# One pool of four PSUM banks for turned attention weights and for side jobs, and buffers of turned weights in sets of four

## What was changed

The buffers become 20, in 5 sets of four: a head takes one free set, and after each product `pv(G, kt)` the four buffers that it read (one of each head) become a set again, by a table worked out when the program is built. The three banks `ps_t` and the bank `ps_m` become one pool of four: a second table goes through the steps and gives each step's transposes, and then each side job, the bank that is expected to be free first (a copy's bank two steps after its step, a job's three after its last). The user then waits for the former user of that bank, a copy or a job. No computation changes. The jobs at the two edges of the attention keep banks of their own.

```diff
--- before.py
+++ after.py
@@ -38,7 +38,7 @@
 BATCH_STEPS = 64
 QK_RING = 3
 SP_RING = 13
-PT_RING = 22
+PT_SETS = 5
 LAG = 7
 PV_AT, PV_EVERY = 5, 4
 BY_VECTOR = (1, 3, 6, 8, 12, 14)
@@ -107,9 +107,11 @@
         j.n = n
         done[j.engine] += 1
         j.done = done[j.engine]
+        if j.bank is None and not j.edge:
+            continue
         if j.bank is None:
-            j.bank = 1 + edges % 2 if j.edge else 0
-            edges += j.edge
+            j.bank = 1 + edges % 2
+            edges += 1
         j.before = held.get(j.bank)
         held[j.bank] = j
     return jobs
@@ -210,7 +212,7 @@
         va = [va0, sb("va1", [P, QT, H, 32], F32, att)]
         sp = [sb(f"sp{i}", [P, S], F32, att) for i in range(SP_RING)]
         mn = sb("mn", [P, SP_RING], F32, att)
-        pt = [sb(f"pt{i}", [P, S], F32, att) for i in range(PT_RING)]
+        pt = [sb(f"pt{i}", [P, S], F32, att) for i in range(4 * PT_SETS)]
 
         att.close()
 
@@ -444,9 +446,15 @@
         for s in range(LAG, UNITS + LAG):
             act_before.append(act_before[-1] + by_act(s))
 
-        def products_of(n):
-
-            return 4 * (n // 16) + n % 4 + 1
+        pt_place, pt_free_at = {}, {}
+        free_sets = [(list(range(4 * i, 4 * i + 4)), 0) for i in range(PT_SETS)]
+        for G in range(4 * B):
+            for h in range(4):
+                places, products = free_sets.pop(0)
+                for kt in range(4):
+                    pt_place[16 * G + 4 * h + kt], pt_free_at[16 * G + 4 * h + kt] = places[kt], products
+            for kt in range(4):
+                free_sets.append(([pt_place[16 * G + 4 * h + kt] for h in range(4)], 4 * G + kt + 1))
 
         def wait_moved(eng, s):
 
@@ -456,6 +464,27 @@
             if n - act_before[n]:
                 eng.wait_ge(s_evd, n - act_before[n])
 
+        def wait_emptied(eng, user):
+
+            if isinstance(user, Job):
+                eng.wait_ge(s_done[user.engine], user.done)
+            elif user is not None:
+                wait_moved(eng, user)
+
+        turn_bank, turn_before = {}, {}
+        first_user = {j.bank: j for j in jobs if j.bank is not None and j.step < 0}
+        shared_banks = [(-1 - i, (ps_t[2], ps_t[1], ps_t[0], ps_m)[i], first_user.get((5, 4, 3, 0)[i])) for i in range(4)]
+        for s in range(FIRST, LAST):
+            if LAG <= s < UNITS + LAG:
+                shared_banks.sort(key=lambda entry: entry[0])
+                _, turn_bank[s], turn_before[s] = shared_banks[0]
+                shared_banks[0] = (s + 2, turn_bank[s], s)
+            for j in jobs:
+                if j.bank is None and j.first == s:
+                    shared_banks.sort(key=lambda entry: entry[0])
+                    _, j.place, j.before = shared_banks[0]
+                    shared_banks[0] = (j.step + 3, j.place, j)
+
         def wait_job(eng, *key):
 
             j = job[key]
@@ -477,7 +506,7 @@
                      for t in (sp[SP_RING - 4], sp[SP_RING - 3])]
 
         def bank(j):
-            return (ps_m, ps_s[0], ps_s[1], ps_t[0], ps_t[1], ps_t[2], ps_u)[j.bank]
+            return j.place if j.bank is None else (ps_m, ps_s[0], ps_s[1], ps_t[0], ps_t[1], ps_t[2], ps_u)[j.bank]
 
         block = ctx.enter_context(nc.Block())
 
@@ -796,9 +825,9 @@
             def move_pt(s):
                 act.wait_ge(s_tr, s - LAG + 1)
                 n = s - LAG
-                if n >= PT_RING:
-                    act.wait_ge(s_pv, products_of(n - PT_RING))
-                act.activation(pt[n % PT_RING][:, :], ps_t[s % 3][:, :], ACT.Copy).then_inc(s_eva, 1)
+                if pt_free_at[n]:
+                    act.wait_ge(s_pv, pt_free_at[n])
+                act.activation(pt[pt_place[n]][:, :], turn_bank[s][:, :], ACT.Copy).then_inc(s_eva, 1)
 
             def empty(j):
                 act.wait_ge(s_m, j.n + 1)
@@ -971,9 +1000,9 @@
             def move_pt(s):
                 dve.wait_ge(s_tr, s - LAG + 1)
                 n = s - LAG
-                if n >= PT_RING:
-                    dve.wait_ge(s_pv, products_of(n - PT_RING))
-                dve.tensor_copy(pt[n % PT_RING][:, :], ps_t[s % 3][:, :]).then_inc(s_evd, 1)
+                if pt_free_at[n]:
+                    dve.wait_ge(s_pv, pt_free_at[n])
+                dve.tensor_copy(pt[pt_place[n]][:, :], turn_bank[s][:, :]).then_inc(s_evd, 1)
 
             def statistics(n, b, t):
                 if n == 1:
@@ -1318,10 +1347,9 @@
                 h, kt = (s - LAG) // 4, (s - LAG) % 4
                 if kt == 0:
                     pe.wait_ge(s_exp, 4 * h + 4)
-                if s - 3 >= LAG:
-                    wait_moved(pe, s - 3)
+                wait_emptied(pe, turn_before[s])
                 for qt in range(QT):
-                    i = pe.transpose(ps_t[s % 3][:, P * qt:P * qt + P], sp[(4 * h + qt) % SP_RING][:, P * kt:P * kt + P], ident[:, :])
+                    i = pe.transpose(turn_bank[s][:, P * qt:P * qt + P], sp[(4 * h + qt) % SP_RING][:, P * kt:P * kt + P], ident[:, :])
                 i.then_inc(s_tr, 1)
 
             def pv(G, kt):
@@ -1332,14 +1360,14 @@
                 wait_moved(pe, 4 * (4 * G + 3) + LAG + kt)
                 b, g = G // 4, G % 4
                 for j in range(4):
-                    i = pe.matmul(ps_u[32 * j:32 * j + 32, :], va[b % 2][:, kt, 4 * g + j, :], pt[(16 * G + 4 * j + kt) % PT_RING][:, :],
+                    i = pe.matmul(ps_u[32 * j:32 * j + 32, :], va[b % 2][:, kt, 4 * g + j, :], pt[pt_place[16 * G + 4 * j + kt]][:, :],
                                   start=(kt == 0), stop=(kt == 3))
                 i.then_inc(s_pv, 1)
 
             def fill(j, s):
                 m, b, i = bank(j), j.b, j.i
-                if j.before and s == j.first:
-                    pe.wait_ge(s_done[j.before.engine], j.before.done)
+                if s == j.first:
+                    wait_emptied(pe, j.before)
                 if j.kind == "xT" and b == 0:
                     if i:
                         return
```

## The computation

```python
scores = einsum('bhqd,bhkd->bhqk', Q, K) / sqrt(D) + adj      # Q from layernorm(x), K and V from ctx
scores = where(mask == 0, -inf, scores)
weights = softmax(scores)
out = einsum('bhqk,bhkd->bhqd', weights, V)                   # -> [4, 512, 256]
x = x + out @ Wo.T + bo
x = x + experts(layernorm(x))                                 # top-k routing, 16 experts, shared expert
```

## Baseline

| what | value |
|---|---|
| median of 3 runs | 745.03 us (744.7 to 745.23) |
| the profiled execution's own time | 744.35 us |
| its span from the first to the last instruction | 742.3 us |
| mean granted TensorE clock | 0.994 |
| busy: TensorE matmul, VectorE, ScalarE, GpSimd | 705.8, 600.6, 488.9, 241.9 us |
| copies of turned weights by ScalarE (L801) | 160, 94.9 us busy |
| copies of turned weights by VectorE (L976) | 96, 65.9 us busy |
| transposes (L1324) | 1024 matmul records, 155.7 us busy |

### Profiler output for the unedited kernel

How to read it: one execution, slowest core, us unless ns; L and a number is a source line. 1 busy time by engine, 2 the same in 40 slices (tenths; PEclk the granted TensorE clock), 3 DMA queues, 4 the chain that set the end, 5 groups by cost and what they waited for, 6 DMA issues and landing times.

```text
span 742.3 us, 14887 instructions
## 1 busy us (share of the span) xinstructions
PE 705.8 (95%) x5234; PEld 561.1 (76%) x5234; DVE 600.6 (81%) x1432; ACT 488.9 (66%) x828; POOL 241.9 (33%) x235
## 2 busy tenths in 40 slices
PE   7999999999999999999899997999999999999994
PEld 4555666656566656556577787999999999999994
DVE  4987988899789887985789729888888888888752
ACT  3688887878787898894421117666666666666641
POOL 7419606270354600024101211333333333333323
PEclk9999999999999999999999999999999999999998
DMA  7683555342451324000600147777777776677622
GB/s 256 195 221 109 151 154 127 83 125 55 136 154 45 93 45 128 30 1 1 199 29 1 44 144 226 210 205 204 207 205 207 203 205 198 198 198 201 168 43 28
DMA packets 78380, 100.80 MB, mean 136 GB/s; under 512 B 5744, under 2 KB 55280, under 8 KB 78320
## 3 DMA queue, kind: packets, MB, share of 16 engines
q1 hardware_dynamic: 72176, 91.65, 41.6%
q0 software_dynamic: 6144, 8.39, 6.5%
HBM read 82.20 MB, written 17.83 MB: 135 GB/s over the span
## 4 chain that ended last, share of the span: by engine, by line
PE 74%; DVE 12%; ACT 6%; issue 5%; POOL 1%; DMA 1%; DVEq 0%; ACTq 0%; SPq 0%; POOLq 0%
PE ps_t L1324 11%; PE ps_u L1335 7%; PE ps_t L1414 7%; PE ps_t L1415 7%; PE ps_t L1416 7%; PE ps_s L1306 5%; PE ps_s L1529 4%; PE ps_s L1528 4%; PE ps_s L1530 4%; PE ps_m L1368 3%; ACT sp L794 3%; PE ps_u L1415 2%; PE ps_u L1416 2%; PE ps_u L1414 2%; DVE sp L968 2%
## 5 line engine op out<-in xcount | busy, mean ns | idle before, releaser
L794 ACT ACTIVATE sp<-sp,mn 128x512 f32<-128x512 f32 x256 | 182.0, 726 | 35.1 <-DVE mn L968 34.2
L968 DVE CUSTOM_DVE_ANT_0 sp<-ps_s,am 128x512 f32<-128x512 f32 x256 | 172.4, 685 | 30.0 <-PE ps_s L1306 29.1
L1324 PEld LDWEIGHTS ps_t<-ident,sp 128*128 128x128 f32 x1024 | 119.8, 141 | 78.5 <-issue 37.6
L1324 PE MATMUL ps_t<-ident,sp 128*128 128x128 f32 x1024 | 155.7, 277 | 6.7 <-ACT pt L801 3.4
L1414 PE MATMUL ps_t<-x_hi,w_hi 128*128 128x256 f32 x384 | 111.0, 289 | 2.1 <-DVE x_lo L1241 1.5
L1416 PE MATMUL ps_t<-x_hi,w_lo 128*128 128x256 f32 x384 | 108.6, 283 | 0.0
L1415 PE MATMUL ps_t<-x_lo,w_hi 128*128 128x256 f32 x384 | 108.5, 283 | 0.0
L765 POOL DMA_INDIRECT xg<-xn_rows,idx x32 | 40.4, 1261 | 208.1 <-DVE wt L1236 203.2
L801 ACT ACTIVATE pt<-ps_t 128x512 f32<-128x512 f32 x160 | 94.9, 594 | 16.2 <-PE ps_u L1335 13.6
L1306 PE MATMUL ps_s<-ks,qs 96*128 96x512 bf16 x256 | 97.6, 383 | 0.9 <-DVE mn L968 0.8
L934 ACT ACTIVATE gl<-ps_t 128x256 f32<-128x256 f32 x96 | 36.8, 384 | 78.3 <-PE ps_t L1416 77.2
(11 more groups left out here) (237 smaller groups left out, 1455.1 us busy)
## 6 DMA issues: line engine op xcount, KB each, us to landing
raw<-in_WgT SPq DMA_DIRECT2D x32, 512.0 KB, 4.0
raw<-in_WuT SPq DMA_DIRECT2D x32, 512.0 KB, 3.8
wd<-in_WdT SPq DMA_DIRECT2D x32, 512.0 KB, 4.1
q_stacks<-parts SPq DMA_DIRECT2D x48, 128.0 KB
qs<-q_stacks SPq DMA_DIRECT2D x15, 384.0 KB, 4.4
mk<-in_mask SPq DMA_DIRECT2D x14, 256.0 KB, 6.3
k_parts<-parts SPq DMA_DIRECT2D x24, 128.0 KB
am<-in_adj SPq DMA_DIRECT2D x3, 1024.0 KB, 7.6
```

The costliest lines, as they stand in the source:

```text
L794: act.activation(sp[u % SP_RING][:, :], sp[u % SP_RING][:, :], ACT.Exp, bias=mn[:, u % SP_RING:u % SP_RING + 1], scale=-1.0).then_inc(s_ex ...
L968: dve.tensor_tensor_reduce(sp[u % SP_RING][:, :], ps_s[u % 3][:, :], am[b % 2][:, qt, :], 1.0, LARGEST, ALU.add, ALU.min, mn[:, u % SP_RIN ...
L1324: i = pe.transpose(ps_t[s % 3][:, P * qt:P * qt + P], sp[(4 * h + qt) % SP_RING][:, P * kt:P * kt + P], ident[:, :])
```

## A guess before measuring

The prediction took TensorE's order of work to bound the attention; from 4.2 us of visible waits up to ScalarE's 13.2 us (15 changes: 8.7 us), with VectorE holding part back, it took 5.5 us: 745.0 - 5.5 = 739.5 us, range 734.0 to 744.5.

## On the chip

The edit hardly moved the run time (-0.40%).

The changed kernel takes 742.25 us (median of 6 runs, 741.64 to 743.60) beside 745.27 us for the kernel before: a ratio of 0.9960, with a 95% interval of 0.9943 to 0.9977. In a second series it took 741.84 beside 746.51 us: 0.9946 (0.9927 to 0.9964). It is faster by 3 to 5 us, inside the predicted range and by less than the 5.5 us forecast in the first comparison.

The account below looks back on a forecast made before the run.

Parts of the forecast that it names:

- Step 1: Attention, 80 to 120 us: TensorE's order of work holds the kernel (busy 39.55 of 40 us); more than 0.45 us can be won.
- step 3: Attention: VectorE, at 88% already, will hold part of the gain back; no size of its own, 5.5 us taken in all.
- Step 2: Attention group changes: with sets, copies' wait for the last product (ScalarE 13.2 us in 14 waits) should vanish.
- 4.2 us of visible waits: Attention: TensorE's visible waits for copies, 2.2 and 2.0 us; the gain's lower bound if all of them go.
- 15 changes of 0.58 us: Attention group changes: each late copy's 0.58 us, 8.7 us in all, set beside the upper bound of ScalarE's 13.2 us.
- Step 4: Attention transposes: a fourth bank when no other job holds it, leaning on a copy four steps back, not three; no separate size.
- Step 5: Attention transposes: banks inherited from some 77 late-emptied jobs, a third costing 0.20 us, without gain: 750 us; chance of slower 0.13.

## Review

### Why the prediction was right in time and direction, and wrong in one step

**The main cause.** The kernel became faster because copies of turned weights no longer wait for a group's last product. With the sets of four alone, and the banks as before, the kernel took 740.31 us beside 747.48 us (0.9904, interval 0.9883 to 0.9925). With the pool of four banks alone it took 749.40 us (1.0025, 1.0013 to 1.0037). The whole change measured 0.9960 and, in a second series, 0.9946: the pool gives back a part of what the sets win.

**Step 1, that TensorE's order of work holds the attention and its waits on late copies are what can be won: right, save where VectorE holds it (step 3).** With the sets alone, eight changes from one group of four heads to the next became 0.63 us shorter each, 5.0 us in all, and the attention ended 5.75 us earlier.

**Step 2, the size of the sets' part: right, though not at every group change.** The forecast took 5.5 us, between 4.2 us of visible waits and 15 changes of 0.58 us. Only eight of fifteen paid. The chain of waits of the kernel before says why (shares of the stretch by line; L1324 transposes, L1335 products, L1306 scores, ps_m the side jobs, L794 and L801 ScalarE). From 84 to 104 us, where a change paid:

```profile
by line: PE ps_t L1324 32.7%; PE ps_u L1335 20.1%; PE ps_m L1384 17.3%; PE ps_s L1306 14.7%; ACT sp L794 6.6%; ACT pt L801 5.3%; issue 2.8%; ACT us L876 2.4%; ACTq L800 0.2%
```

From 130 to 150 us, where none did:

```profile
by line: PE ps_t L1324 35.1%; PE ps_u L1335 19.9%; PE ps_m L1398 17.3%; PE ps_s L1306 15.8%; PE ps_m L1368 8.6%; PE ps_m L1388 2.2%; issue 1.2%; DVE q L1027 0.7%; DVEq L967 0.1%; DVEq L975 0.1%
```

ScalarE holds 14.3% of the first chain (6.6 + 5.3 + 2.4) and nothing of the second, which is TensorE's own work for 98.9%: there the late copy held up nobody.

**Step 3, that VectorE would hold part of the gain back: true in places only.** From 295 to 310 us the chain of the kernel before goes through VectorE, and no group change there paid:

```profile
by line: issue 36.6%; DVE sp L968 28.2%; DVE pt L976 12.4%; DVE stats L983 7.2%; DVE mn L968 4.1%; DVE mv L988 2.5%; PE ps_s L1306 1.5%; PE ps_t L1324 1.5%; DVE rc L1039 1.2%; DVE rs L1003 1.1%; DVE rs L1004 1.1%; DVE xn L1011 1.1%; DVEq L9
```

At 130 to 150 us it was TensorE's own work instead.

**Step 4, that a fourth bank lets the transposes lean on a copy four steps back: wrong.** The pool also took in the side jobs. By the table the change builds, 36 of 256 turns wait for a copy four steps back and 39 for one only two steps back; before, every turn had three. The turns that come nearer cost more than those that moved away save: the transposes at 107.33 us of the changed kernel start 0.67 us after the job before them, where it was 0.44 us before, as they wait for the copy of the tile turned two steps before. Set turn by turn (a turn is the four transposes of one step) beside the kernel with the sets alone, from the nineteenth turn on, where the granted clock is 1.00 in both, the 36 turns on a copy two steps back come 2.3 us later in sum, the 36 on a copy four steps back 1.9 us earlier and the 69 on a side job 0.6 us earlier. The 2.3 us lie at eight turns, all behind a side job that itself turns tiles: they start 0.63 to 1.14 us after that job, where it is 0.44 or 0.49 us with the sets alone.

That distance is the cause, and not the jobs' emptying, as two other tables show, in which only the assumed time of a job's bank was changed. Taken as free two steps after the job instead of three, no turn waits for a copy two steps back: 739.70 us beside 741.84 for the whole change on the same chip, and the attention ends 6.43 us ahead of the kernel before instead of 3.65. The eight turns start 0.44 or 0.49 us after the job again, and from the nineteenth turn on the attention gains 1.3 us on the kernel with the sets alone, in one profile of each. So a fourth bank did pay once it brought no copy nearer. Taken as free after four steps, 104 turns wait for a copy two steps back: 751.61 us. Beside the sets alone, 95 such turns from the nineteenth on come 11.7 us later in sum, the 50 on a side job 0.1 us. In that table fewer turns wait for a job, and they reuse its bank later, so if late jobs were the cost it should have been at least as fast as the whole change.

**Step 5, the rival with a slower time (transposes that wait for banks which side jobs empty late, 750 us): half right.** The pool does cost, but through near copies, for which turns and side jobs wait; that it took 749.40 us alone is near the rival's figure for another reason. The sets' gain was larger.

So the forecast of 5.5 us came near the sets' part alone, and the net gain of 3 to 5 us is smaller since the fourth bank, as this table hands it out, was a loss where the forecast counted on a gain. That the time still lies in the range is in part chance: the sets alone won 7.2 us by the time of the kernel, more than the forecast, and the pool took some of it back.

### What to carry to other kernels

When buffers are shared in a pool, count for every user how far back the last user of its buffer lies, and compare the shortest distance with that of the separate rings: one more buffer in a pool can bring users nearer to each other than they were, and here it paid only in the table that kept every turn at least three steps from the copy it waits for. Free buffers by what has read them, not by the order in which they were filled; a ring of 22 waited where 20 in sets did not. Before multiplying a wait by the number of its places, look at each kind of place in the chain of waits: here 8 of 15 late copies paid, and of the 36 near ones from the nineteenth turn on 8 cost.

### What the runs showed of the hardware

Of the two profiles of the changed kernel, one shows TensorE's granted clock fall to 0.50, the lower level of 1.2 GHz, in the first routing rounds (stretch, then busy us of each engine, clock, DMA share, GB/s):

```profile
358.00:360.00 2.00, 1.74 (x7) 1.46 (x8) 1.42 (x8) 0.00 (x0) 0.00 (x0) 0.78 1.05 397
360.00:362.00 2.00, 2.00 (x7) 1.51 (x6) 1.16 (x5) 0.60 (x1) 0.00 (x0) 0.50 1.09 358
```

and the other does not:

```profile
358.00:360.00 2.00, 1.23 (x6) 1.09 (x7) 1.42 (x8) 0.00 (x0) 0.00 (x0) 1.00 1.05 396
360.00:362.00 2.00, 2.00 (x11) 1.55 (x10) 1.93 (x10) 0.60 (x1) 0.00 (x0) 1.00 1.08 355
```

In the first TensorE had stood idle for 2.04 us before 358.26 us, waiting for VectorE's counts; the matmuls took 0.63 us each instead of 0.39, and the kernel lost 1.5 us of its lead, from 4.17 to 2.65 us. In the second it had stood idle for 2.03 us at the same place, the clock stayed, and so did the lead: 3.65 us before the routing rounds, 3.67 us after. So the idle time alone does not decide it, and these 1.5 us are the clock, and not the change. The profiles of the kernels with the sets alone, with the pool alone, and with a job's bank taken as free after two steps show the same fall, and each lost 1.5 us over the routing rounds (the first of them went from 5.75 to 4.26 us ahead). What a change in the attention is worth is therefore read here at the last logits, ahead of the routing. In the Trainium skill, the page "TensorE: Matmul & The Clock Gate" (Part 1: The HAM clock gate) says that the number of matmuls which a kernel runs at the slow clock at its start differs from run to run. Here two profiles of one kernel differ in mid-kernel too, by the 1.5 us.
